# A graph network layer: range check and residual on GpSimd, counts on TensorE, output norm on ScalarE

**Trace summary.** How to read it: one execution, slowest core, us unless ns; L and a number is a source line. 1 busy time by engine, 2 the same in 40 slices (tenths; PEclk the granted TensorE clock), 3 DMA queues, 4 the chain that set the end, 5 groups by cost and what they waited for, 6 DMA issues and landing times. The chain is left out here.

```text
span 555.9 us, 19126 instructions
## 1 busy us (share of the span) xinstructions
PE 490.0 (88%) x5284; PEld 389.5 (70%) x5284; DVE 495.1 (89%) x2150; ACT 475.4 (86%) x1986; POOL 255.9 (46%) x320
## 2 busy tenths in 40 slices
PE   0389999999999999999999999999999999999950
PEld 0167777777877777777877777778777777777740
DVE  1548999999999999999999999999999999999972
ACT  0279999999999999999999999999999999999841
POOL 3012255454555454544454554544545545445553
PEclk9989999999999999999999999999999999999975
DMA  4011011121111211122111112212112112211110
GB/s 104 0 49 48 22 50 32 58 58 57 57 55 30 56 38 47 57 57 57 57 40 45 55 30 57 57 57 57 55 30 57 32 53 57 57 48 30 31 29 22
DMA packets 36764, 26.16 MB, mean 47 GB/s; under 512 B 2688, under 2 KB 36736, under 8 KB 36736
## 3 DMA queue, kind: packets, MB, share of 16 engines
q1 hardware_dynamic: 36736, 25.83, 16.6%
HBM read 21.63 MB, written 4.19 MB: 46 GB/s over the span
## 5 line engine op out<-in xcount | busy, mean ns | idle before, releaser
L656 POOL TENSOR_TENSOR rstd<-var,minus_half 128x4 f32<-128x4 f32 (+1 forms) x128 | 136.4, 1066 | 249.8 <-ACT var L573 246.6
L456 PEld LDWEIGHTS pre<-tab,onehot 128*128 128x128 bf16 x2880 | 171.8, 98 | 27.1 <-issue 0.6
L456 PE MATMUL pre<-tab,onehot 128*128 128x128 bf16 x2880 | 181.9, 219 | 0.0
L569 ACT ACTIVATE squares<-pre 128x128 bf16<-128x128 f32 x480 | 127.3, 290 | 20.3 <-PE pre L456 20.2
L851 DVE SCALAR_TENSOR_TENSOR pre<-pre,rstd,g1o 128x128 f32<-128x128 f32 x480 | 135.1, 347 | 0.0
L569 ACT ACTIVATION_READ_ACCUMULATOR squares<-pre 128x1 f32 x480 | 106.5, 222 | 0.0
L875 DVE SCALAR_TENSOR_TENSOR agg<-msg,wgt,agg 128x128 f32<-128x128 f32 x320 | 91.7, 343 | 0.0
L446 PE MATMUL pre<-tab,ident 128*128 128x512 bf16 x288 | 78.6, 382 | 1.7 <-ACT msg L579 1.7
L579 ACT ACTIVATE msg<-pre 128x512 f32<-128x512 f32 (+1 forms) x128 | 73.9, 577 | 0.3 <-PE pre L464 0.3
L464 PE MATMUL pre<-bias_rows,ones 128*128 128x512 bf16 (+1 forms) x128 | 46.9, 367 | 1.3 <-DVE pre L851 0.9
L609 ACT ACTIVATE signs<-adj_sb,below 128x512 bf16<-128x512 f32 x64 | 46.8, 731 | 0.0
(11 more groups left out here) (163 smaller groups left out, 1069.7 us busy)
## 6 DMA issues: line engine op xcount, KB each, us to landing
adj_sb<-in_adj SPq DMA_DIRECT2D x32, 256.0 KB, 2.8
xt_sb<-in_xt SPq DMA_DIRECT2D x32, 128.0 KB, 2.3
xt_late<-in_xt SPq DMA_DIRECT2D x32, 128.0 KB, 2.1
x_sb<-in_x SPq DMA_DIRECT2D x32, 128.0 KB, 2.3
out<-y SPq DMA_DIRECT2D x32, 128.0 KB, 2.6
w<-in_L_gnn_W SPq DMA_DIRECT2D x2, 128.0 KB, 2.3
bias<-in_L_gnn_b SPq DMA_DIRECT2D x2, 64.0 KB, 3.7
bias<-in_L_gnn_be SPq DMA_DIRECT2D x1, 64.0 KB, 4.5
```

The costliest lines, as they stand in the source:

```text
L456: last = pe.matmul(pre[T.bank][:, q, :], pick, tab[:, G.par, part, jb, 0:O], start=False, stop=(jb == NH - 1 and part == 2), skip_group_ch ...
L569: last = nc.scalar.activation(squares[:, T.buf, q, :], pre[T.bank][:, q, :], ACT.Square, accum_out=ssq[:, T.buf, q:q + 1])
L656: pool.tensor_tensor(rstd[:, T.buf, 0:kn], var1[:, T.buf, 0:kn], minus_half[:, 0:kn], ALU.pow).then_inc(rstd_done, 1)
```

**Old kernel.**

| What | Value |
|---|---|
| device time, median of 3 | 557.58 us (557.53 to 558.4) |
| the profiled execution | 557.71 us, span 555.9 us |
| PE (TensorE matmul) busy | 490.0 us (88%) |
| DVE (VectorE) busy | 495.1 us (89%) |
| ACT (ScalarE) busy | 475.4 us (86%) |
| POOL (GpSimd) busy | 255.9 us (46%) |
| signs L609, ACT | x64, mean 731 ns, and an accumulator read of 204 ns behind each |
| output norm L906, DVE | two to a graph, 333 ns each, started 0.51 us apart from first to what follows |
| range check L798 and L800, DVE | 0.21 and 0.15 us, started 0.2 us apart from first to what follows |
| 520 to 540 us, the drain | DVE busy 18.94 us, PE 13.67, ACT 12.14, POOL 12.34 |

**Computes.**

```python
m_j = einsum('bnd,do->bno', x, W1[:D]);  m_i = einsum('bnd,do->bno', x, W1[D:])
pre = m_j[:, None, :, :] + m_i[:, :, None, :] + b1
msg = gelu(layernorm(pre, g1, be1), approximate=False)
agg = einsum('bijo,bij->bio', msg, adj)
updated = layernorm(concatenate([x, agg], -1) @ W2 + b2, g2, be2)
out = layernorm(x + updated)              # no gain or bias
```

**Change tried.** The range check's two passes become two compares on GpSimd, and TensorE counts their results against the mask. GpSimd's residual parts and the compares stand ahead of the powers of a slot; the powers for the update and for the output stand behind. The output norm becomes a scale and shift on ScalarE with a small shift computed by VectorE. The three products for the rich weights run together ahead of the accumulations.

```diff
         def count_rich(G):
             nc.tensor.wait_ge(rich_done, G.n)
+            nc.tensor.wait_ge(seen_done, G.n)
+            for jb in range(NH):
+                cols = slice(jb * P, (jb + 1) * P)
+                for h in range(NH):
+                    nc.tensor.matmul(unfit_ps[:, jb:jb + 1], mask[:, G.par, h, cols], ones[:, 0:1], start=(h == 0), stop=False)
+                    nc.tensor.matmul(unfit_ps[:, jb:jb + 1], reached[:, 0, h, cols], minus_one[:, :], start=False, stop=False)
+                    nc.tensor.matmul(unfit_ps[:, jb:jb + 1], reached[:, 1, h, cols], ones[:, 0:1], start=False, stop=(h == NH - 1))
...
-        def see_range(G, side):
-            act = nc.scalar
...
-            ins = act.activation(signs[:, side], adj_sb[:, G.par], ACT.Sign, bias=below[:, side:side + 1], accum_out=seen[:, side:side + 1])
+        def see_range(G, side, at):
+            pool = nc.gpsimd
+            wait(pool, acc_done, at)
+            pool.wait_ge(adj_in[G.par], 16 * G.m)
+            wait(pool, richat_psd, G.n - 1)
+            pool.tensor_tensor(pool_carrier[:, side:side + 1], minus_half[:, 0:1], minus_half[:, 0:1], ALU.mult)
+            ins = pool.tensor_scalar(reached[:, side], adj_sb[:, G.par], (SMALLEST, LARGEST)[side], None, ALU.is_ge)
...
+        def out_norm(G):
+            act = nc.scalar
+            act.wait_ge(shift3_done, G.n)
+            for h in range(NH):
+                last = act.activation(y[:, G.par, h, :], y[:, G.par, h, :], ACT.Identity, bias=shift3[:, h:h + 1], scale=rstd3[:, h:h + 1])
+            last.then_inc(y_done, 1)
...
-        def out_norm(G):
+        def out_shift(G):
             dve = nc.vector
             dve.wait_ge(rstd3_done, G.n)
-            for h in range(NH):
-                last = dve.tensor_scalar(y[:, G.par, h, :], y[:, G.par, h, :], moments3[:, h, 0:1], rstd3[:, h:h + 1], ALU.subtract, ALU.mult)
-            last.then_inc(y_done, 1)
+            wait(dve, y_done, G.n - 1)
+            dve.scalar_tensor_tensor(shift3[:, :], moments3[:, :, 0], -1.0, rstd3[:, :], ALU.mult, ALU.mult).then_inc(shift3_done, 1)
...
         def pe_graph(g, c):
...
                 if i == 1 and there(g, c + 1):
+                    count_rich(graph(g, c + 1))
                     table_less(graph(g, c + 1), 0, hi_done, less_hi)
                 if i == 1 and there(g, c):
                     rich_rank_products(graph(g, c))
-                if i == 1 and there(g, c + 1):
-                    count_rich(graph(g, c + 1))
...
         def pool_graph(g, c):
             for i in range(S):
                 if i == 0 and there(g, c - 3):
-                    residual(graph(g, c - 3), 1, accs_before(g, c, i))
-                if i == 1 and there(g, c - 3):
-                    residual(graph(g, c - 3), 2, accs_before(g, c, i))
+                    residual(graph(g, c - 3), 2, accs_before(g, c, i + 1))
+                if i == 1 and there(g, c + 2):
+                    see_range(graph(g, c + 2), 0, accs_before(g, c, i + 1))
                 if i == 2 and there(g, c - 2):
-                    rstd_update(graph(g, c - 2))
+                    residual(graph(g, c - 2), 0, accs_before(g, c, i + 1))
+                if i == 2 and there(g, c + 2):
+                    see_range(graph(g, c + 2), 1, 0)
                 if i == 3 and there(g, c - 2):
-                    residual(graph(g, c - 2), 0, accs_before(g, c, i))
-                if i == 3 and there(g, c - 3):
-                    rstd_out(graph(g, c - 3))
+                    residual(graph(g, c - 2), 1, accs_before(g, c, i + 1))
                 if there(g, c, i):
                     rsqrt(step(g, c, i)[1])
+                if i == 1 and there(g, c - 2):
+                    rstd_update(graph(g, c - 2))
+                if i == 2 and there(g, c - 3):
+                    rstd_out(graph(g, c - 3))
...
         def dve_graph(g, c):
...
-                if i == 3 and there(g, c + 1):
-                    keep_weights(graph(g, c + 1), KTOT * (2 * g + c - 1) + (S - 1) * BASE_TILES)
-                    check_range(graph(g, c + 1))
-                if i == 3:
-                    rich_part(g, c)
+                if i == 3 and there(g, c):
+                    rich_weights(graph(g, c), KTOT * (2 * g + c - 1))
...
+                        if i == 3 and q == 0 and there(g, c + 1):
+                            keep_weights(graph(g, c + 1), KTOT * (2 * g + c - 1) + (S - 1) * BASE_TILES)
+                        if i == 3 and q == 1 and there(g, c - 3):
+                            out_shift(graph(g, c - 3))
```

More of the change, by code:

```diff
@@ L86, in gnn_kernel @@
         upto_row = sb("upto_row", [P, N], bf16)
-        one_two = sb("one_two", [P, 2], bf16)
+        minus_one = sb("minus_one", [P, 1], bf16)
         order = sb("order", [P, NH, N])
@@ L140, in gnn_kernel @@
         weight_i = sb("weight_i", [P, NH, 8], i32)
[L141 to L144, removed]
+        reached = sb("reached", [P, 2, NH, N], bf16)
         top = sb("top", [P, 2, NH, 2, EXTRACTED])
@@ L149, in gnn_kernel @@
         agg_t = sb("agg_t", [P, NH, P])
-        over = sb("over", [P, 3 * NH + 2])
+        over = sb("over", [P, 4 * NH])
         least = sb("least", [P, 2])
-        limit = sb("limit", [P, 3 * NH + 2])
+        limit = sb("limit", [P, 4 * NH])
         rich = sb("rich", [P, NH, 2], bf16)
@@ L186, in gnn_kernel @@
         rstd3 = sb("rstd3", [P, NH])
+        shift3 = sb("shift3", [P, NH])
         y = sb("y", [P, 2, NH, O])
         carrier = sb("carrier", [P, 6])
-        over_by = sb("over_by", [P, 3 * NH + 2])
+        pool_carrier = sb("pool_carrier", [P, 2])
+        over_by = sb("over_by", [P, 4 * NH])
         over1 = sb("over1", [P, 1])
@@ L207, in gnn_kernel @@
         sel_ps = small_ps[:, N:N + P].bitcast(bf16).rearrange("p (h j) -> p h j", h=NH)
-        counts_ps = small_ps[:, N + P:N + P + 3 * NH]
-        degrees_ps = small_ps[:, N + P:N + P + 6 * NH].rearrange("p (a s) -> p a s", a=2)
-        twice_ps = degrees_ps[:, 1, 0:NH]
+        counts_ps = small_ps[:, N + P:N + P + 4 * NH]
+        unfit_ps = counts_ps[:, 3 * NH:4 * NH]
         upto_ps = counts_ps[:, NH:3 * NH].rearrange("p (h a) -> p h a", h=NH)
@@ L247, in gnn_kernel @@
         seen_done = sem("seen_done")
-        twice_done = sem("twice_done")
-        range_done = sem("range_done")
         wgt_done = sem("wgt_done")
@@ L287, in gnn_kernel @@
         rstd3_done = sem("rstd3_done")
+        shift3_done = sem("shift3_done")
         y_done = sem("y_done")
@@ L375, in degrees @@
                 for jb in range(NH):
-                    last = nc.tensor.matmul(degrees_ps[:, :, h], mask_t[:, jb, h * P:(h + 1) * P], one_two[:, :],
+                    last = nc.tensor.matmul(counts_ps[:, h:h + 1], mask_t[:, jb, h * P:(h + 1) * P], ones[:, 0:1],
                                             start=(jb == 0), stop=(jb == NH - 1))
@@ L601, in order_codes @@
                            scale=-float(1 << PAYLOAD_BITS)).then_inc(code_done, 1)
-        def see_range(G, side):
-            act = nc.scalar
-            act.wait_ge(adj_in[G.par], 16 * G.m)
-            wait(act, range_done, G.n - 1)
-            wait(act, seen_done, G.n - 1)
-            ins = act.activation(signs[:, side], adj_sb[:, G.par], ACT.Sign, bias=below[:, side:side + 1], accum_out=seen[:, side:side + 1])
-            if side:
-                ins.then_inc(seen_done, 1)
         def copy_agg_t(G):
@@ L662, in rstd_update @@
             pool.tensor_tensor(rstd2[:, :], veps[:, :], minus_half[:, 0:NH], ALU.pow).then_inc(rstd2_done, 1)
+        def see_range(G, side, at):
[5 more added lines that the diff above has]
+            ins = pool.tensor_scalar(reached[:, side], adj_sb[:, G.par], (SMALLEST, LARGEST)[side], None, ALU.is_ge)
+            if side:
+                ins.then_inc(seen_done, 1)
         def residual(G, part, at=0):
@@ L786, in number_rich @@
             wait(dve, over_done, G.n - 1)
[L787 to L800, removed]
+            dve.tensor_tensor(over[:, :], over[:, :], counts_ps, ALU.max).then_inc(over_done, 1)
         def select_rich(G, s_free):
@@ L811, in select_rich, with rich_weights @@
             last.then_inc(sel_done, 1)
-        def rich_weight(G, q, a_free):
+        def rich_weights(G, a_free):
             dve = nc.vector
[L816 to L823, removed]
+            dve.wait_ge(adjr_done, G.n)
+            dve.wait_ge(rankr_done, G.n)
+            wait(dve, acc_done, a_free)
+            for q in range(RICH_SLOTS):
+                last = dve.scalar_tensor_tensor(chosen[:, G.par, q, :], rich_ps[:, 1, :], own_rank[:, q:q + 1], adj_r[:, :],
+                                                ALU.is_equal, ALU.mult, accum_out=wgt_r[:, G.par, q:q + 1])
+            last.then_inc(wgtr_done, 1)
         def make_onehot(G, T):
@@ L975, in act_graph @@
                     square(step(g, c, i)[1])
+                if i == 0 and there(g, c - 4):
+                    out_norm(graph(g, c - 4))
```

(32 more changed lines are left out.)

**Outcome.** Change in run time: +1.6%.

The changed kernel takes 566.71 us (566.17 to 567.08) against 557.56 us before: ratio 1.0162, 95% interval 1.0146 to 1.0178. It is 9.2 us slower.

The account below looks back on a forecast made before the run. It took one chain through four nearly full engines, led by TensorE, as the bound: 15.88 us a graph, at most 0.35 gained, 0.32 of matmuls added, so 15.85, with perhaps 1 us from the drain; 555.5 us, range 548 to 564.

Parts of the forecast that it names:

- The gain from taking the sign passes off ScalarE is 0.35 us a graph: ScalarE, step 2: without two sign passes of about 0.93 us each, sel_t comes at most about 0.35 us earlier.
- the 15.88 of the prediction: Loop before the change: one graph takes 15.88 us, read from the two key_f rows of VectorE.
- The 12 counting matmuls cost 0.32 us a graph: TensorE: 12 added one-column matmuls a graph at about 0.027 us each, 0.32 us together.
- they eat the relief: Loop: 0.32 us of matmuls against at most 0.35 us gained, leaving 15.85 us a graph, 1 us less in 32.
- the strongest way to the other side: GpSimd's multiply and compare before step 2's power make the output's power late for VectorE's shift; slower overall had chance 0.35.
- the sum behind 555.5 us: Loop at 15.85 us a graph, 1 us less in 32, and the drain perhaps 1 us more gain.
- VectorE's slack of about 1.6 us: VectorE in the loop: only a wait beyond about 1.6 us would make each graph longer.
- The compare takes about 0.7 us: GpSimd, ahead of step 2's power: a compare of about 0.7 us, beside 0.73 for the multiply and 1.0 for the power.
- the 2 us forecast: VectorE at the new shift: wants the output's power near 297, which comes near 299, so a 2 us wait.
- If the wait counts, each graph is longer by 0.3 us, with the matmuls by up to 0.4, and the time is near 568 us: Loop, if VectorE's wait exceeds its slack: 0.3 us more a graph, up to 0.4 with matmuls, ending near 568 us.
- The drain may give 1 us more: Drain, VectorE busy 18.94 of 20 us: losing norm, range check and count wait may save 1 us more.

**Why the prediction was wrong.**

The main cause: the change gives ScalarE and VectorE relief, but two of its own parts cost more than that relief. Without these two parts the changed kernel was 9.2 us faster than the kernel before (547.9 us, with the 12 counting matmuls left out and the small shift of the output norm put in slot 0), about 1.7 us of it behind the last traced instruction. Putting the matmuls in gave 560.05 us, 12.1 us more, 2.4 us of it behind the last traced instruction. Moving the shift between the rich accumulations of slot 3, as the change has it, gave 566.7 us, another 6.7. By parts of the span, the loop of 27 graphs went from 425.0 us to 417.9, 425.8 and 429.7, and the drain from 48.1 us to 47.7, 48.0 and 51.0.

- *The gain from taking the sign passes off ScalarE is 0.35 us a graph, the rest becomes idle.* Right in kind and near in size: 15.74 us a graph (the mean; the 15.88 of the prediction is one of the longer graphs, which alternate with shorter ones of 15.6) fell to 15.48, 0.26 us, once both costly parts were out, and TensorE's wait for sel_t fell from 17.2 us to 4.7 over those graphs.
- *The 12 counting matmuls cost 0.32 us a graph.* Right: they take 0.31 us in the trace, and the loop with the shift in slot 0 was longer by 0.295 us a graph with them than without. In the Trainium skill, "TensorE: Matmul & The Clock Gate", section "Back-to-back issue gap", a matmul of 1 to 64 columns has an issue floor of about 25 ns; the trace agrees, with 26 ns from one to the next. That they eat the relief was also right: with the shift in slot 0 the graph took 15.77 us against 15.74 before. Added to the kernel before, the same 12 matmuls cost only 0.03 us a graph, because there ScalarE is late: its squares started 0.40 us behind the end of step 2's gather, and 0.12 us with the matmuls added, so a later gather hardly made sel_t later. With the relief they start 0.12 us behind it even without the matmuls. A later gather then delays everything behind it, and the matmuls cost their time in full. So with them in, the loop is as long with the relief as without it (425.8 us both).
- *The late power on GpSimd, and VectorE's wait for it at the shift, is only the strongest way to the other side.* This is the step that failed. The chain was drawn rightly, multiply, compare, power of step 2, output's power, shift. But the sum behind 555.5 us leaves it out, on the condition that it costs only where the wait exceeds VectorE's slack of about 1.6 us. The wait at the shift was 1.24 us a graph in the loop (45.6 us in all, with longer ones in the drain), below that bound, and the loop was longer all the same: VectorE fell behind in slot 2, and TensorE waited 0.46 us for what VectorE makes there. The bound was on the wrong quantity. With the shift in slot 0 the kernel took 560.05 us, though VectorE still waited 1.1 us a graph for GpSimd, now for the power of step 2 itself. With the second compare moved behind the powers, nothing else changed, it took 562.5, with 0.8 us of wait at the shift. What goes with the time is how late the scaling of step 2 starts, counted from the start of the multiply that heads the chain: 4.4 to 4.7 us in the changed kernel (15.92 us a graph), 3.5 and 3.2 in these two (15.77 both). That this start sets the loss is read from the timelines, and no run changed it alone. In the changed kernel that scaling stood 1.3 us behind its own power, because the output's power, the shift and an accumulation came first.
- *The compare takes about 0.7 us.* Mis-sized: 1.49 us, with 0.15 us more for a small multiply ahead of it. It had no row in the trace before, and the prediction names no source for its size. The wait was nevertheless shorter than the 2 us forecast, because VectorE came to the shift later than assumed: 2.8 us after the multiply's start and not 1. With the compare out of the chain, the loop's extra 0.15 us a graph was gone.
- *If the wait counts, each graph is longer by 0.3 us, with the matmuls by up to 0.4, and the time is near 568 us.* The loop showed 0.18 with both, of which 0.145 is the shift's: 15.92 against 15.77 us with the shift in slot 0. The total of 566.7 us came near 568 in part by luck: the loop lost less than that sum has, and the drain, which was to gain, lost 2.8 us. Without the counts, and the wait in place, the loop was shorter by 0.18 us a graph and not by 0.31. A circle would explain this that runs from step 2's gather over upd, GpSimd, the shift, VectorE's slot 2 and back to TensorE, and spans two graphs, so that work on TensorE counts about half. That circle was argued from the timelines; only the halved price was measured.
- *The drain may give 1 us more.* Wrong in sign: it took 2.8 us longer. The shift stands ahead of the last rich accumulation, and TensorE's next product (turn_ps) needs that accumulation; so one graph's end waits for the output power of the graph before it. In the drain the shift waited 2.26 us once, and TensorE stood 7.2 us in all for the rich accumulation, against 4.9 with the shift in slot 0. With the shift in slot 0 the drain was back at 48.0 us, and with only the compare moved it stayed at 50.5.

**What to carry to other kernels.**

A small instruction can cost more than the large one that it replaces, if it is put where its input is not yet there: in an engine that works in program order it holds up everything behind it, so place it by when its input lands, and behind the work that others need first. The length of a wait does not say what it costs: ask how much later the instruction behind it starts than its own input would let it. When engines are balanced to a few per cent, relieving one is worth only what the next one has left. Work added to that next one is free only as long as it waits. So price each half of a trade in the state in which the other half leaves the kernel. A wait that is named as a risk, with a size near the slack, belongs into the sum, and an operation without a row in the trace needs a wide bound.

**What the runs showed of the hardware.**

The compare on GpSimd, 128x512 from fp32 to bf16, takes 1.49 us, while a multiply-add of the same shape from int32 to fp32 in the preamble takes 0.62. From the answers on their lines, the first of the changed kernel and the second of the kernel before (ns min/median/max):

```profile
L675 POOL TENSOR_SCALAR reached<-adj_sb x64: 1488/1494/1772, 13.4 to 506.6; 128x512 bf16<-128x512 f32 x64
```

```profile
L1250 POOL TENSOR_SCALAR order<-order_i x1: 621/621/621, 3.3 to 3.3; 128x512 f32<-128x512 int32 x1
```

The median is the minimum but for 6 ns, and with the second compare behind the powers it was the same (1493 ns), so the time does not hang on what runs beside it in one of these places. VectorE's 128x512 operation from fp32 to bf16 on the same input, the mask, takes 0.42 us. In the Trainium skill, "GPSIMD Engine Reference", section 4.1, one-input elementwise work is called roughly line-rate; the preamble's multiply, 1.2 ns an element, fits that, the compare, 2.9 ns an element, does not. Whether the compare, the bf16 output or the two together make it slow was not tried.
